# An output bias added inside the projection's PSUM bank instead of on the residual by GpSimd

## The chip, the cores and the metric

The kernel runs on one core of a Trainium2 chip. The metric is the device time of one execution in microseconds. The core has five engines with queues of their own: TensorE (PE in the profile, its weight loads apart as PEld), VectorE (DVE), ScalarE (ACT), GpSimd (POOL) and SyncE (SP), which here only issues DMAs.

## The reference

One transformer layer over 32 batches of 128 tokens with 256 features: a cross attention with 16 heads of 16 features, and a mixture of 8 experts of which each token takes 2, both as additions to a residual.

```python
x = x + _L0_xcond_ref(_layernorm(x), ctx, ctx, tau[:, None], delta, Wq, bq, Wk, bk, Wv, bv, Wo, bo)
x = x + _L0_ffn_ref(_layernorm(x), router_w, w_gate, w_up, w_down)

# in _L0_xcond_ref, after q, k, v with their biases:
scores = einsum('blhe,bshe->bhls', qh, kh) * tau[:, None, None, :] + delta[:, None, None, :]
out = einsum('bhls,bshd->blhd', softmax(scale * scores), vh).reshape(B, L, D)
return out @ Wo.T + bo
```

The last line is the one that the change is about: the output bias `bo`, one row of 256 values that is the same for all tokens. The kernel puts the value bias into the same row (`bo + Wo bv`), since the softmax weights of a token sum to one.

## The kernel before

The residual stream stays in SBUF as `X1`, 32 blocks of 128 partitions (tokens of a batch) by 256 columns. The work has two parts. The attention part (until about 375 us) runs over 128 steps `loc`, four to a batch (`j = loc % 4`) and eight to a pair of batches (`s = loc % 8`), unrolled 32 at a time (`attention_blocks`), with two of the four blocks of 32 in a hardware loop. Each engine goes through the same steps with its own list of what it does in each, and the engines meet at semaphores; the order within an engine is the order in the code. The expert part (from about 395 us) runs over 72 tiles of routed rows and has nothing of the change in it. In the attention part GpSimd, beside norms, also splits the experts' weights into a high and a low part (L767) and scatters the routed rows (L727).

Products are made in the rounded type fp32r, each as three: high times high, high times low, low times high (`SPLIT`). The work of one batch on the way that the change touches:

- TensorE (`project`, L1265): at s = 1 and s = 5, for the batch `bl = (loc - 9) // 4`, waits for `ont_ready` (the transposed attention output, high part by ScalarE in L1074, low part by VectorE in L869) and makes 2 x 3 products of 128 rows by 256 columns into bank 7, then signals `wo_done`. Even batches fall on s = 1, where it stands ahead of the fill of that step (the transposes of the context, L1240, which wait for VectorE's L912); odd ones on s = 5, where it stands behind the fill (twelve products of the K projection, L1247). Behind both comes L1348 (a transpose of the row maxima) and then the scores of the next step, L1187, L1193, L1199 and L1206, of which L1206 waits for ScalarE's L1046. The fills go on until batch 27's projection; the last four batches have none beside them.
- VectorE at j = 2 (L827): waits for `wo_done` and `x_biased`, adds bank 7 to the batch's block of `X1`, then takes the statistics of the second norm (L830, L836).
- GpSimd at j = 2: three small steps (L710, L712, L715) make rstd and shift of that norm; ScalarE's L1098 applies them (`XP`), and TensorE transposes the result (L1336).
- GpSimd at s = 7 (L762): for the pair of batches whose first norm ScalarE has just applied (`xn_ready`), adds the bias row `bo_all`, which is the same on all partitions, to both blocks of `X1`, and signals `x_biased`. It is queued ahead of the last L767 of a block of 16 steps, of the first norm's rstd (L746 to L752), and of the next L710.
- At the start, TensorE makes `Wo bv` in bank 7 (L1276), VectorE adds it to `bo_all` (L819) and signals `bias_ready`; behind that in VectorE's queue are the statistics of the next pair (L849, L853) and the low part of the first tokens (L912).

`sel` is a constant of fp32r ones and zeros that the scores use: `sel[p, i, :]` is 1 where `p % 32 == i`, else 0. `PADH` is 32.

Of the kernel before, what the change touches and what calls it, by code (L numbers as in the profile page):

```python
# [66 lines left out]
def build(nc, x, ctx_in, tau, delta, Wq, bq, Wk, bk, Wv, bv, Wo, bo, router, w_gate, w_up, w_down, out):  # L67
# [8 lines left out]
    with ExitStack() as stack:  # L76
# [64 lines left out]
        at += G * P  # L141
        NMT = W[:, at:at + P]
        at += P
        QB = sb("QB", [P, 2, KC, 2, UT])
        AT = sb("AT", [P, 2, 2, G * P])
        before = AT[:, 0, 0, 0:P]
# [78 lines left out]
        ln1_stats = sem("ln1_stats")  # L225
        ln1_rstd = sem("ln1_rstd")
        xn_ready = sem("xn_ready")
        x_biased = sem("x_biased")
        pj_filled = sem("pj_filled")
        pj_free = sem("pj_free")  # L230
        max_found = sem("max_found")
# [306 lines left out]
        def bank(i):  # L538
            return PS[:, i, :]
# [135 lines left out]
        @block.gpsimd  # L675
        def _(pool):
            def const(ins):
                ins.then_inc(pool_const, 1)

            const(pool.memset(ident[:, :], 0.0))  # L680
            const(pool.memset(before, 1.0))
            const(pool.memset(minus_half[:, :], -0.5))
            const(pool.memset(PAD[:, :], 0.0))
            const(pool.memset(NM[:, :, :], 0.0))
            const(pool.iota(expert_i[:, :], [[1, NE]], base=0, channel_multiplier=0))
            const(pool.iota(base_i[:, :], [[REG, NE]], base=0, channel_multiplier=0))
            const(pool.iota(out_rows[:, :], [[0, 2], [L, NB]], base=0, channel_multiplier=1))
            const(pool.iota(j_i[:, :], [[P, NB]], base=0, channel_multiplier=0))
            const(pool.iota(t_i[:, :], [[1, NT]], base=0, channel_multiplier=0))
            pool.wait_ge(pool_const, 10)  # L690
            const(pool.affine_select(out=ident[:, :], in_=ident[:, :], compare_op=ALU.not_equal, fill=1.0,
                                     base=0, pattern=[[-1, P]], channel_multiplier=1))
            const(pool.affine_select(out=before, in_=before, compare_op=ALU.is_gt, fill=0.0,
                                     base=0, pattern=[[1, P]], channel_multiplier=-1))
            const(pool.iota(PAD[:, D + 1:D + 2].bitcast(I32), [[0, 1]], base=TOK, channel_multiplier=1))
            const(pool.memset(V[:, :, :, :, :], 0.0))
            pool.wait_ge(pool_const, 14)
            const(pool.memset(V[:, :, :, :, E:E + 1], 1.0))

            def step(it, loc):  # L700
                ul, s, j, w = loc // 8, loc % 8, loc % G, loc % 16

                if j == 2:
                    bl = (loc - 10) // G
                    if inside(it, BPI, bl, NB):
                        pool.wait_ge(ln2_step, it * BPI * 3 + 3 * (bl + 1))
                        if inside(it, BPI, bl - 1, NB):
                            pool.wait_ge(xp_ready, it * BPI + bl)
                        pass_waits(pool)
                        pool.tensor_scalar(rstd2[:, :], mv2[:, 1:2], LN_EPS, None, ALU.add).then_inc(ln2_rstd, 1)  # L710
                        pool.wait_ge(ln2_rstd, it * BPI * 3 + 3 * bl + 1)
                        pool.tensor_tensor(rstd2[:, :], rstd2[:, :], minus_half[:, 0:1], ALU.pow).then_inc(ln2_rstd, 1)  # L712
                        pool.wait_ge(ln2_rstd, it * BPI * 3 + 3 * bl + 2)
                        pass_waits(pool)
                        pool.tensor_scalar(shift2[:, :], mv2[:, 0:1], rstd2[:, 0:1], -1.0, ALU.mult, ALU.mult  # L715
                                           ).then_inc(ln2_rstd, 1)

                if w in SCATTER_AT:
                    i = SCATTER_AT[w]
                    gl = (loc - 32 - w) // 16  # L720
                    if inside(it, GPI, gl, NG):
                        bl = RB * gl + i
                        pool.wait_ge(route_step, it * GPI * NR + NR * (gl + 1))
                        pool.wait_ge(xp_copied, it * BPI * 2 + 2 * (bl + 1))
                        pass_waits(pool)
                        for k in range(2):
                            pool.indirect_dma_start(  # L727
                                routed[:, :], bass.IndirectOffsetOnAxis(ap=slot[:, gl % 2, i, k:k + 1].bitcast(U32), axis=0),
                                XP[:, bl % RING, k, :], None).then_inc(scattered[bl % RING], 16)

                if j == 3:
                    bl = (loc - 11) // G
                    if inside(it, BPI, bl, NB):
                        pool.wait_ge(xp_ready, it * BPI + bl + 1)
                        pass_waits(pool)
                        pool.tensor_copy(XP[:, bl % RING, 1, 0:D], XP[:, bl % RING, 0, 0:D]).then_inc(xp_copied, 1)
                        pool.tensor_copy(XP[:, bl % RING, :, D + 1].bitcast(I32),
                                         out_rows[:, :].rearrange("p (k b) -> p k b", k=2)[:, :, bass.ds(it * BPI + bl, 1)]
                                         .rearrange("p k o -> p (k o)")).then_inc(xp_copied, 1)

                if s == 0 and inside(it, UPI, ul + 2, NU):
                    pool.wait_ge(ln1_stats, it * UPI * 4 + 4 * (ul + 3))
                    if inside(it, UPI, ul + 1, NU):
                        pool.wait_ge(xn_ready, it * UPI * UB + UB * (ul + 2))
                    pass_waits(pool)
                    pool.tensor_scalar(ln_rstd[:, :], ln_mv[:, :, 1], LN_EPS, None, ALU.add).then_inc(ln1_rstd, 1)  # L746
                    pool.wait_ge(ln1_rstd, it * UPI * 3 + 3 * (ul + 2) + 1)
                    pool.tensor_tensor(ln_rstd[:, :], ln_rstd[:, :], minus_half[:, :], ALU.pow).then_inc(ln1_rstd, 1)
                    pool.wait_ge(ln1_rstd, it * UPI * 3 + 3 * (ul + 2) + 2)
                    pass_waits(pool)  # L750
                    for b in range(UB):
                        ins = pool.tensor_scalar(ln_shift[:, b:b + 1], ln_mv[:, b, 0:1], ln_rstd[:, b:b + 1], -1.0,  # L752
                                                 ALU.mult, ALU.mult)
                    ins.then_inc(ln1_rstd, 1)

                if s == 7 and inside(it, UPI, ul + 2, NU):
                    pool.wait_ge(xn_ready, it * UPI * UB + UB * (ul + 3))
                    if isinstance(it, int) and it * UPI + ul + 2 == 0:
                        pool.wait_ge(bias_ready, 1)
                    for b in range(UB):  # L760
                        xb = X1[:, bass.ds((it * (UPI * UB) + UB * (ul + 2) + b) * D, D)]
                        pool.tensor_tensor(xb, xb, bo_all[:, :], ALU.add).then_inc(x_biased, 1)  # L762

                if 10 <= w and inside(it, 2, loc // 16, NE):
                    i = w - 10
                    pool.wait_ge(high_ready, (it * 2 + loc // 16) * 6 + i + 1)
                    pool.tensor_tensor(split_chunk(1, i), w_raw[:, i * CHW:(i + 1) * CHW],  # L767
                                       split_chunk(0, i).bitcast(F32), ALU.subtract).then_inc(low_ready, 1)

            attention_blocks(pool, step)  # L770
            experts_pool(pool)

        @block.vector
        def _(dve):
# [34 lines left out]
            def step(it, loc):  # L809
                ul, s, j, w = loc // 8, loc % 8, loc % G, loc % 16  # L810

                if isinstance(it, int) and it == -1 and loc == SPI // 2 + 1:
# [4 lines left out]
                                           odd_head[:, :].unsqueeze(2).to_broadcast([P, 2, NB]), ALU.mult))  # L817
                    dve.wait_ge(bias_turned, 1)
                    dve.tensor_tensor(bo_all[:, :], bank(7)[:, 0:D], bo_all[:, :], ALU.add).then_inc(bias_ready, 1)  # L819

                if j == 2:
                    bl = (loc - 10) // G
                    if inside(it, BPI, bl, NB):
                        dve.wait_ge(wo_done, it * BPI + bl + 1)
                        dve.wait_ge(x_biased, it * BPI + bl + 1)
                        xb = X1[:, bass.ds((it * BPI + bl) * D, D)]
                        dve.tensor_tensor(xb, bank(7)[:, 0:D], xb, ALU.add).then_inc(ln2_step, 1)  # L827
                        dve.wait_ge(ln2_step, it * BPI * 3 + 3 * bl + 1)
# [320 lines left out]
        def _(pe):  # L1149
# [109 lines left out]
            def project(it, loc):  # L1259
                bl = (loc - 9) // G  # L1260
                if inside(it, BPI, bl, NB):
                    pe.wait_ge(ont_ready, it * BPI + bl + 1)
                    for k in range(KC):
                        for i, (a, c) in enumerate(SPLIT):
                            ins = pe.matmul(bank(7)[:, 0:D], ONT[a][:, k, :], WoT[c][:, k, :],  # L1265
                                            start=(k == 0 and i == 0), stop=(k == KC - 1 and i == 2))
                    ins.then_inc(wo_done, 1)

            def step(it, loc):
# [111 lines left out]
```

## Time and profile before

| | us |
|---|---|
| median of three runs | 804.31 |
| lowest and highest | 803.37, 804.98 |
| the profiled execution | 802.85 |
| its span | 801.1 |
| TensorE busy in it | 693.3 |
| VectorE, ScalarE, GpSimd busy | 400.7, 334.7, 350.7 |

The page gives the busy time of each engine over the span, the span in 40 slices of 20 us, and groups of instructions by line. A group of TensorE instructions is labelled by the rows and columns of the array that it uses (128*128, 32*128). Matmuls are pipelined: a start is recorded, an end is modelled, so the distance from start to start tells what one costs in a stream, and its duration is longer than that. Idle time in brackets stands before the row's first instruction, with the one that ended it; "issue" means that the engine waited for nothing that the profile shows. The span starts with the first instruction, and all times in rows count from there.

### The profile page before, as it was taken

How to read it: one execution, taken by the hardware profiler on the slowest of the kernel's cores; microseconds unless marked ns; L12 is line 12 of the kernel's file. 1: busy time of each engine (PE TensorE's matmuls, PEld its weight loads, DVE VectorE, ACT ScalarE, POOL GpSimd, SP SyncE). 2: the span in 40 equal slices, each digit the busy share in tenths (PEclk: the TensorE clock that was granted, in tenths of full speed). 3: DMA queues.
4: the chain of work that ended last, by engine and by line, in shares of the span. 5: the costliest groups of instructions: out<-in, count | busy, mean ns of one | idle time of the engine just before them, and what ended most of it. 6: DMA issues, size and time to landing. Idle time of an engine off the chain costs nothing. (4 is left out here: it accounts for less than half of the span.)

```text
span 801.1 us, 21198 instructions
## 1 busy us (share of the span) xinstructions
PE 693.3 (87%) x6795; PEld 601.7 (75%) x6796; DVE 400.7 (50%) x959; ACT 334.7 (42%) x648; POOL 350.7 (44%) x531
## 2 busy tenths in 40 slices
PE   4799999997999999974099999999999799999930
PEld 3688888886888888863088888888888688888820
DVE  4366676765667677654334444443434244444410
ACT  2366666665676767561033323232323123232200
POOL 3135457575475757565403323233323233333430
PEclk9799999998999999996599999999999899999985
DMA  4224445463618181714593454536364533333227
GB/s 141 83 65 181 138 176 196 155 218 128 217 55 310 48 293 40 277 42 119 138 346 57 94 165 98 161 53 204 59 198 98 150 52 56 53 58 58 28 33 216
DMA packets 54538, 105.26 MB, mean 131 GB/s; under 512 B 6456, under 2 KB 44608, under 8 KB 50752
## 3 DMA queue, kind: packets, MB, share of 16 engines
q1 hardware_dynamic: 29952, 74.20, 26.2%
q0 software_dynamic: 13440, 17.90, 13.5%
q10 hardware_dynamic: 11072, 12.14, 5.6%
q8 instruction: 50, 0.82, 0.4%
q14 instruction: 24, 0.20, 0.1%
HBM read 57.99 MB, written 50.43 MB: 135 GB/s over the span
## 5 line engine op out<-in xcount | busy, mean ns | idle before, releaser
L371 POOL DMA_INDIRECT sums<-V,META x72 | 111.7, 1551 | 257.1 <-issue 214.8
L495 PE MATMUL PS<-W,XST_high 128*128 x576 | 187.4, 407 | 0.0
L429 DVE TENSOR_TENSOR w_raw<-PS,w_raw 128x512 f32<-128x512 f32 x72 | 49.8, 692 | 174.4 <-ACT w_raw L403 174.4
L495 PEld LDWEIGHTS PS<-W,XST_high 128*128 128x128 f32 x576 | 104.7, 192 | 19.3
L521 PE MATMUL PS<-W,HST_high 128*128 x576 | 112.9, 294 | 6.5 <-DVE V L444 6.3
L403 ACT ACTIVATE w_raw<-PS 128x512 f32<-128x512 f32 x72 | 43.1, 599 | 173.3 <-PE PS L495 173.3
L495 PE MATMUL PS<-W,XST_low 128*128 x288 | 114.1, 396 | 0.0
L1064 ACT ACTIVATE AT<-PS,delta_col 128x1024 f32<-128x1024 f32 x64 | 71.4, 1116 | 62.9 <-PE PS L1206 61.5
L521 PEld LDWEIGHTS PS<-W,HST_high 128*128 128x128 f32 x576 | 89.2, 191 | 7.3 <-issue 7.1
L860 DVE TENSOR_REDUCE NM<-PS 128x8 f32<-128x1024 f32 x64 | 78.0, 1219 | 17.5 <-PE PS L1199 16.3
L521 PE MATMUL PS<-W,HST_low 128*128 x288 | 81.7, 284 | 0.0
L727 POOL DMA_INDIRECT routed_rows<-XP,slot x64 | 64.3, 1004 | 33.0 <-issue 18.9
L1187 PE MATMUL PS<-QB,Kt 32*128 32x256 f32 x512 | 73.2, 403 | 3.6 <-issue 3.6
L1193 PE MATMUL PS<-Kt,QB 32*128 32x128 f32 x1024 | 75.0, 285 | 0.0
L396 ACT ACTIVATE XST_high<-PS 128x256 fp32r<-128x256 f32 x72 | 27.7, 385 | 103.6 <-PE PS L482 102.6
L767 POOL TENSOR_TENSOR W<-w_raw,W 128x512 fp32r<-128x512 f32 x48 | 61.3, 1282 | 13.9 <-ACT W L1143 13.8
L495 PEld LDWEIGHTS PS<-W,XST_low 128*128 128x128 f32 x288 | 54.9, 191 | 12.2
L1193 PEld LDWEIGHTS PS<-Kt,QB 32*128 32x128 f32 x1024 | 62.6, 187 | 0.1
L1247 PE MATMUL PS<-W 128*128 128x256 f32 x384 | 56.5, 299 | 3.5 <-DVE QB L901 1.8
L360 POOL COPY META<-XP 128x2 int32<-128x2 int32 x72 | 53.0, 736 | 7.7 <-DMA XP<-routed_rows 7.7
L1247 PEld LDWEIGHTS PS<-W 128*128 128x128 f32 x384 | 50.1, 199 | 7.4 <-DVE W L912 3.2
L521 PEld LDWEIGHTS PS<-W,HST_low 128*128 128x128 f32 x288 | 55.0, 191 | 0.0
(163 smaller groups left out, 1289.7 us busy)
## 6 DMA issues: line engine op xcount, KB each, us to landing
split_weights<-W SPq DMA_DIRECT2D x14, 1536.0 KB
W<-split_weights SPq DMA_DIRECT2D x14, 1536.0 KB, 8.5
XP<-routed_rows ACTq DMA_DIRECT2D x72, 129.0 KB, 2.1
X<-in_x_dram SPq DMA_DIRECT2D x16, 256.0 KB, 2.8
CTX<-in_ctx_dram SPq DMA_DIRECT2D x16, 256.0 KB, 3.5
w_raw<-in_L_ffn_w_gate_dram SPq DMA_DIRECT2D x8, 512.0 KB
w_raw<-in_L_ffn_w_up_dram SPq DMA_DIRECT2D x8, 512.0 KB
w_raw<-in_L_ffn_w_down_dram SPq DMA_DIRECT2D x8, 512.0 KB
```

Source lines behind the costliest of these rows:

```text
L360: pool.tensor_copy(META[:, t % TPI, :].bitcast(I32), XS[:, t % TPI, D:PW].bitcast(I32)).then_inc(meta_ready, 1)
L371: pool.indirect_dma_start(sums[:, :], bass.IndirectOffsetOnAxis(ap=META[:, t % TPI, 1:2].bitcast(U32), axis=0), YS[:, t % TPI, :], None, c ...
L429: dve.tensor_tensor(HS[:, t % 2, :], bank(2 * (t % 2) + 1), SG[:, t % 2, :], ALU.mult).then_inc(h_ready, 1)
L495: ins = pe.matmul(bank(2 * (t % 2) + n), XST[a][:, t % 2, k * P:(k + 1) * P], W[:, bass.ds(w0 + (b * EW + (2 * k + n) * F), F)], start=(k ...
L521: ins = pe.matmul(bank(6)[:, 0:D], HST[a][:, t % 2, c * P:(c + 1) * P], W[:, bass.ds(w0 + (b * EW + GUW + c * D), D)], start=(c == 0 and i ...
L727: pool.indirect_dma_start(routed[:, :], bass.IndirectOffsetOnAxis(ap=slot[:, gl % 2, i, k:k + 1].bitcast(U32), axis=0), XP[:, bl % RING, k ...
L767: pool.tensor_tensor(split_chunk(1, i), w_raw[:, i * CHW:(i + 1) * CHW], split_chunk(0, i).bitcast(F32), ALU.subtract).then_inc(low_ready, 1)
L860: dve.tensor_reduce(NM[:, 2 * h:2 * h + 2, 0:G], PS[:, 0:2, :].rearrange("p r (g s) -> p r g s", g=G), AX.X, ALU.max, negate=True).then_in ...
L1064: act.activation(AT[:, (m - 1) % 2, :, :].rearrange("p r t -> p (r t)"), PS[:, 2:4, :].rearrange("p r t -> p (r t)"), ACT.Exp, scale=SCALE ...
L1187: pe.matmul(bank(2 + r)[:, 2 * c * P:2 * (c + 1) * P].rearrange("p (n l) -> p n l", n=2), Kt[group(m - 1, r), ou, c, ot], QB[group(m - 1, ...
L1193: pe.matmul(bank(r)[:, (2 * c + n) * P:(2 * c + n + 1) * P], QB[group(m, r), nu, c, n, nt], Kt[group(m, r), nu, c, nt], start=(c == 0 and ...
L1247: ins = pe.matmul(bank(5)[:, c * UT:(c + 1) * UT], wt[a][:, k, c * P:(c + 1) * P], src[b][:, k, :], start=(k == 0 and i == 0), stop=(k == ...
```

## The change

The bias row is no longer added to the residual. GpSimd's two additions per pair of batches go, and with them the semaphore `x_biased` and VectorE's wait for it. At the start VectorE makes two more rows: it copies `bo_all` to `bo_split` on partitions 0 to 63 in the rounded type, and then puts `bo_all` less that rounded value on partitions 32 to 63. In each projection TensorE first makes one more product, of 64 rows: `sel[0:64, 0, :]`, which has ones on partitions 0 and 32 and zeros elsewhere, times `bo_split[0:64, :]`. That puts the high and the low part of the bias on all 128 tokens in bank 7, and the six products add onto it. The new product stands behind the wait for `ont_ready`; in the first projection TensorE also waits for `bias_ready` at 3.

```diff
@@ sb
+        bo_split = W[:, at:at + D]
+        at += D
@@ semaphores
-        x_biased = sem("x_biased")
@@ gpsimd
-                if s == 7 and inside(it, UPI, ul + 2, NU):
-                    pool.wait_ge(xn_ready, it * UPI * UB + UB * (ul + 3))
-                    if isinstance(it, int) and it * UPI + ul + 2 == 0:
-                        pool.wait_ge(bias_ready, 1)
-                    for b in range(UB):
-                        xb = X1[:, bass.ds((it * (UPI * UB) + UB * (ul + 2) + b) * D, D)]
-                        pool.tensor_tensor(xb, xb, bo_all[:, :], ALU.add).then_inc(x_biased, 1)
@@ vector
                     dve.tensor_tensor(bo_all[:, :], bank(7)[:, 0:D], bo_all[:, :], ALU.add).then_inc(bias_ready, 1)
+                    dve.wait_ge(bias_ready, 1)
+                    dve.tensor_copy(bo_split[0:2 * PADH, :], bo_all[0:2 * PADH, :]).then_inc(bias_ready, 1)
+                    dve.wait_ge(bias_ready, 2)
+                    low = slice(PADH, 2 * PADH)
+                    dve.tensor_tensor(bo_split[low, :], bo_all[low, :], bo_split[low, :].bitcast(F32), ALU.subtract
+                                      ).then_inc(bias_ready, 1)
...
                         dve.wait_ge(wo_done, it * BPI + bl + 1)
-                        dve.wait_ge(x_biased, it * BPI + bl + 1)
@@ tensor
                     pe.wait_ge(ont_ready, it * BPI + bl + 1)
+                    if isinstance(it, int) and it * BPI + bl == 0:
+                        pe.wait_ge(bias_ready, 3)
+                    pe.matmul(bank(7)[:, 0:D], sel[0:2 * PADH, 0, :], bo_split[0:2 * PADH, :], start=True, stop=False)
                     for k in range(KC):
                         for i, (a, c) in enumerate(SPLIT):
                             ins = pe.matmul(bank(7)[:, 0:D], ONT[a][:, k, :], WoT[c][:, k, :],
-                                            start=(k == 0 and i == 0), stop=(k == KC - 1 and i == 2))
+                                            start=False, stop=(k == KC - 1 and i == 2))
```

## Rows read from the trace of the kernel before

**Rows 1.** The page: busy us (share) xinstructions, and TensorE's busy tenths in 40 slices.
```profile
PE 693.3 (87%) x6795; PEld 601.7 (75%) x6796; DVE 400.7 (50%) x959; ACT 334.7 (42%) x648; POOL 350.7 (44%) x531
...
PE   4799999997999999974099999999999799999930
```

**Rows 2.** Waits of TensorE, 60 to 340 us: us in total, times, longest us.
```profile
PE PS L1187 <- issue: 3.6, 1, 3.6
PE PS L1240 <- DVE W L912: 2.9, 11, 0.3
PE PS L1206 <- ACT W L1046: 2.9, 7, 0.4
PE PS L1265 <- DVE W L869: 2.4, 8, 0.3
```

**Rows 3.** Groups by line, whole span: busy us, mean ns, idle before and its releasers.
```profile
L762 POOL TENSOR_TENSOR X<-X,bo_all 128x256 f32<-128x256 f32 (+1 forms) x32 | 22.6, 727 | 15.5 <-ACT XN L1108 12.8 <-DVE bo_all L819 2.7
...
L827 DVE TENSOR_TENSOR X<-PS,X 128x256 f32<-128x256 f32 (+1 forms) x32 | 13.6, 424 | 19.1 <-PE PS L1265 19.0
...
L815 DVE COPY bv_rep<-bv_col 128x256 f32<-128x256 f32 x1 | 0.3, 263 | 0.0
```

**Rows 4.** Timeline of TensorE, an odd batch: start us, us, engine, line, what, count.
```profile
211.98 0.88 PE L1265 MATMUL PS<-W 128*128 128x256 f32 x6
212.70 0.27 PE L1348 MATMUL PS<-ident,NM 128*128 128x128 f32 x1
212.90 0.48 PE L1187 MATMUL PS<-QB,Kt 32*128 32x256 f32 x2
...
213.22 0.38 PE L1187 MATMUL PS<-QB,Kt 32*128 32x256 f32 x2
...
213.43 0.38 PE L1187 MATMUL PS<-QB,Kt 32*128 32x256 f32 x2
```

**Rows 5.** Waits of all engines, 100 to 400 us: the weight loads' for nothing shown.
```profile
PEld PS L1187 <- issue: 11.2, 44, 3.9
...
PEld PS L1290 <- issue: 5.3, 26, 0.4
```

**Rows 6.** Timeline of TensorE, two even batches: projection, then the context's transposes.
```profile
153.90 0.97 PE L1265 MATMUL PS<-W 128*128 128x256 f32 x6
155.21 0.66 PE L1240 MATMUL PS<-ident,CTX 128*128 128x128 f32 x4 [0.34 <-DVE W L912]
...
221.03 0.98 PE L1265 MATMUL PS<-W 128*128 128x256 f32 x6 [0.31 <-DVE W L869]
222.22 0.65 PE L1240 MATMUL PS<-ident,CTX 128*128 128x128 f32 x4 [0.21 <-DVE W L912]
```

**Rows 7.** Timeline of TensorE at the end of the attention part, without fills.
```profile
343.77 0.98 PE L1265 MATMUL PS<-W 128*128 128x256 f32 x6 [0.78 <-DVE W L869]
...
366.42 0.44 PE L1336 MATMUL PS<-ident,XP 128*128 128x128 f32 x2 [1.84 <-ACT XP L1098]
...
368.21 1.63 PE L1265 MATMUL PS<-W 128*128 128x256 f32 x6
```

**Rows 8.** Timeline: the start (VectorE, TensorE), and a wait of VectorE for itself.
```profile
18.82 0.69 DVE L912 TENSOR_TENSOR W<-PS,W 128x512 fp32r<-128x512 f32 x1
...
19.57 0.66 PE L1240 MATMUL PS<-ident,CTX 128*128 128x128 f32 x4 [1.42 <-DVE W L912]
...
218.71 0.25 DVE L853 BATCH_NORM_AGGREGATE ln_mv<-ln_stats 128x2 f32<-128x6 f32 x2 [0.15 <-DVE ln_stats L849]
```

**Rows 9.** Timeline of GpSimd and ScalarE behind a pair of additions.
```profile
222.02 1.41 POOL L762 TENSOR_TENSOR X<-X,bo_all 128x256 f32 x2
...
225.38 0.23 POOL L710 TENSOR_SCALAR rstd<-mv 128x1 f32<-128x1 f32 x1
...
226.45 0.27 POOL L715 TENSOR_SCALAR shift<-mv,rstd 128x1 f32<-128x1 f32 x1 [0.21 <-POOL rstd L712]
...
226.93 0.60 ACT L1098 ACTIVATE XP<-X,shift,rstd 128x256 f32 x1 [0.18 <-POOL shift L715]
```

## The prediction

> **What bounds the kernel now.** The profiled execution took 802.85 us, of which 801.1 us are the span; the median of the three runs is 804.31 us. I form the sum against the 802.85 us and carry it to the median by adding the difference of 1.46 us. I read first the page's busy times and slices [rows 1]: TensorE matmuls cover 87% of the span, and in the attention part (slices 3 to 17, each 20 us) nearly every slice is at nine tenths or more, while VectorE, ScalarE and GpSimd stand at half or below over the span. The reader is to see two blocks of dense TensorE work with a hole between them (slices 18 to 20). Everything that the change touches lies in the first block, so the second is only shifted. Next, the list of waits of TensorE between 60 and 340 us [rows 2]: 2.9 + 2.9 + 2.4 us of waits for other engines, and one stop of 3.6 us that no engine ended. So 280 us hold some 12 us of visible idling: what lands on TensorE here is paid in full, except where it falls directly ahead of one of these few waits; what leaves another engine is worth something only if it shortens one of them.
>
> **Removed: 32 additions on GpSimd and one wait on VectorE.** The additions take 0.727 us each, 22.6 us in all, yet nothing is listed as waiting for them; VectorE's addition L827, which also waited for them, sat idle 19.1 us and 19.0 of these went to the projection L1265 [rows 3]. So on the direct path they cost nothing. They cost something through GpSimd's order. At 222.02 us two of them run for 1.41 us, and everything behind them is late: the first step of the second norm's rstd, L710, starts only at 225.38, its third step L715 ends at 226.72, and ScalarE's L1098 starts at 226.93 after 0.18 us of idling for it [rows 9]. ScalarE's queue in this place is what ends TensorE's wait at L1206, which comes 7 times in the list with up to 0.4 us [rows 2]. With GpSimd 1.4 us earlier, 0.18 us of the chain goes each time; after that ScalarE's own earlier work is late next, so no more than that. I count 7 x 0.18 = 1.3 us as the most and take -1.0 us; below it the end is 0, above it the whole 2.9 us.
>
> **Added on TensorE: one product per batch, 32 in all.** It streams 256 columns as the six products of L1265 do. Those six begin at 211.98 and the next instruction at 212.70, so one slot is 0.12 us [rows 4]. That is the least that the new one can take where TensorE doesn't wait. But it isn't of their form. Their label is 128*128; its weights are 64 rows, so it would read 64*128. The trace has no such product between two of 128 rows. The nearest rows are the changes to and from 32 rows or 32 columns. From L1348 (128*128) to L1187 (32*128) the starts lie 0.20 us apart instead of 0.12, and the first pair of L1187 then lasts 0.32 us to the next pair's start (212.90 to 213.22) where the following one needs 0.21 [rows 4]: a loss of 0.08 + 0.11 = 0.19 us. The weight loads say the same from another side: in front of L1187 the load sat idle for (11.2 - 3.9) / 43 = 0.17 us each time, with nothing to wait for, and in front of L1290, which follows the products of 32 columns, for 5.3 / 26 = 0.20 us [rows 5]; between two loads of the same form such idling isn't there. I take 0.17 us for each change of form, and two of them for each new product, into it and out of it. The ends are 0 and 0.20 us. I take the value near the upper end because it is from the only rows in which the form changes; the lower end would need a half-height product to be handled as a full one.
>
> The Trainium skill, "TensorEngine Tiling (Array Packing)", section "Key Properties", says that changing the tiling mode, not just the tile, drains the TensorE, and its section "Tiling Modes" lists 64x128 as a mode of its own. The rows show the break at 32 rows and at 32 columns; whether 64 rows make one too, none shows. By the rule each new product pays its slot and two drains, which makes the sum of this forecast; without it the sum is that of rival B.
>
> *Odd batches (step s = 5).* The product comes behind the twelve of the K projection's fill, L1265 starts without idling, and L1348 follows without idling [rows 4]. All is paid: 0.12 + 2 x 0.17 = 0.46 us. Batches 1 to 27 run beside fills: 14 x 0.46 = 6.4 us. The later chain (L827, the statistics, GpSimd, L1098, L1336) begins at the projection and moves along with TensorE, so it makes no new wait.
>
> *Even batches (s = 1).* Here the projection sits in a hole: behind it the context transposes wait for VectorE's L912, which 11 times took 2.9 us, or 0.26 us each [rows 2], and L912's chain starts ahead of the projection. There are two forms [rows 6]. At 221.03 TensorE has waited 0.31 us for L869 already, so it is empty, the change into the new form costs nothing more, and 0.12 + 0.17 = 0.29 us is added; the wait behind shows 0.21 us. At 153.90 it comes without a wait, 0.46 us is added, and the wait behind shows 0.34 us. The shown wait counts from the end of the last product. A product lasts 0.88 - 5 x 0.12 = 0.28 us from start to end [rows 4], but without a wait the next starts 0.12 us after it, so the true cover is 0.16 us larger: 0.37 against 0.29, and 0.50 against 0.46. Some rounds will have less, and I charge 14 x 0.03 = 0.4 us. If that cover were gone, these would cost 14 x 0.38 = 5.3 us.
>
> *Batches 28 to 31* have no fill beside them. The first three follow a wait for L869 (0.78 us at 343.77), so 0.29 us each; nothing covers it, since the chain through ScalarE's XP (1.84 us of waiting at 366.42) starts at the projection. The last runs in 1.63 us instead of 0.98, so I take 0.6 us for it [rows 7]. Sum 1.5 us.
>
> **Added on VectorE, once, at the start.** Behind L819 come a copy of 64 rows to the rounded form and a subtraction, each behind a wait for its forerunner. Copy: as L815, 0.26 us [rows 3]; subtraction: as L827, the same kind with the same 256 columns, 0.42 us [rows 3]; and 0.15 us for each wait for VectorE's own last result, as in front of L853 [rows 8]. Together 1.0 us. Queued behind them on VectorE are the statistics, and then L912 at 18.82, for which TensorE waits 1.42 us at 19.57 [rows 8]. That stretch is a relay, so the whole 1.0 us is paid; the least is 0.
>
> TensorE's new wait for the split bias is met some 30 us earlier and costs nothing. The stop of 3.6 us [rows 2] I leave as it is.
>
> **The sum.** +6.4 + 0.4 + 1.5 + 1.0 - 1.0 = +8.3 us. 802.85 + 8.3 = 811.2 us for a profiled run, and 804.3 + 8.3 = 812.6 us for the median.
>
> **The rivals.**
> *B: no break at 64 rows.* The product costs its slot alone: 14 x 0.12 + 3 x 0.12 + 0.2 + 1.0 - 1.0 = +2.2 us, 806.5 us; without the start's term 805.5. For it: half height isn't quarter height, and no row shows it. Against it: both changes of form that the trace has show the break.
> *C: the cover on even batches fails.* VectorE's L827 is freed 0.29 to 0.46 us later, and L912 for the context, behind it in the queue, feeds the next fill. If TensorE then waits there, or if the break is nearer 0.25 us, the 5.3 us are added: +13.2 us, 817.5 us. Against it: at the fill there is slack in most rounds, since its waits don't appear in the list [rows 2].
> *D: not slower.* It takes B's product and a larger gift from GpSimd: with 1.4 us less ahead of L710, ScalarE's queue runs early enough that L1206's 2.9 us and L1265's 2.4 us of waits all go. Then 2.2 + 1.0 - 5.3 = -2.1 us, 802.2 us. It decides where ScalarE moves by over 0.4 us in each round instead of 0.18 us [rows 2, 9]. Against it: ScalarE idled only 0.18 us for GpSimd there.
>
> **How the numbers follow.** Forecast 0.70, B 0.15, C 0.10, D 0.05. The range for 8 in 10 runs from B's low end, 805.5, to C, 817.5 us. A measurement of this kernel can tell some 0.2% (1.6 us) from no change. Faster by more is D alone, 0.03; within 0.2% is the rest of D and B's low end, 0.08; slower is the remainder, 0.89.
>
> **What would show it.** Right: the new products labelled 64*128, L1265's first load idle some 0.17 us behind them and the new load idle as long ahead, odd projections some 0.46 us longer up to L1348, even ones with L912's wait gone, L1206's wait down from 0.4 to about 0.25 us. Loads without idling would mean B; a wait at the fill L1247 or a wait for L912 of the old length behind a later projection, C; L1206's wait gone, D. At the start, L912 near 19.8 us instead of 18.82. What would make it wrong: the 3.6 us stop changing its size, or a break at 64 rows of another size than at 32.

## The result, and the profile after

The changed kernel took 813.37 us (812.4 to 814.63) against 804.0 us (803.37 to 804.98) before: a ratio of 1.0116, with a 95% interval of 1.0099 to 1.0134. That is +9.4 us, slower; forecast were 812.6 us and +8.3 us. The profiled execution of it has a span of 811.7 us against 801.1.

The page of the changed kernel, busy times:

```profile
PE 703.1 (87%) x6827; PEld 606.8 (75%) x6828; DVE 399.6 (49%) x961; ACT 334.3 (41%) x648; POOL 328.2 (40%) x499
```

TensorE has 32 more instructions and 9.8 us more busy time, GpSimd 32 fewer and 22.5 us less: GpSimd gave up more than twice what TensorE took on, and the kernel is slower.

The groups by line over the whole span (busy us, mean ns, idle before):

```profile
L1263 PE MATMUL PS<-W 64*128 64x256 f32 x32 | 12.6, 393 | 5.6 <-DVE W L867 5.2
...
L825 DVE TENSOR_TENSOR X<-PS,X 128x256 f32<-128x256 f32 (+1 forms) x32 | 13.6, 424 | 30.2 <-PE PS L1266 30.1
```

L1263 is the new product, L1266 the six old ones (L1265 before), L825 was L827. VectorE now sits idle 30.2 us for the projection instead of 19.1 [rows 3]: it is what waits for the slower bank, not what makes it slow.

**An odd batch.** TensorE's timeline before (the fill, which [rows 4] leave out, and the product of the next step's values that ends the scores):

```profile
210.47 1.67 PE L1247 MATMUL PS<-W 128*128 128x256 f32 x12
...
214.36 0.41 PE L1221 MATMUL PS<-AT,V 128*32 128x128 f32 x6
```

and the same batch of the changed kernel, from the fill to the scores:

```profile
213.86 1.68 PE L1245 MATMUL PS<-W 128*128 128x256 f32 x12
215.47 0.38 PE L1263 MATMUL PS<-W 64*128 64x256 f32 x1
215.78 0.98 PE L1266 MATMUL PS<-W 128*128 128x256 f32 x6
216.59 0.27 PE L1349 MATMUL PS<-ident,NM 128*128 128x128 f32 x1
```

From the fill's start to the transpose of the maxima it was 212.70 - 210.47 = 2.23 us and is 216.59 - 213.86 = 2.73 us: 0.50 us more for one product. It goes in three pieces. The product starts 1.61 us behind the fill's start, where L1265 started after 1.51 (0.10). L1266 starts 0.31 us behind the product instead of one slot of 0.12 (0.19 more), and the six need 0.81 us instead of 0.72 (0.09). Add the slot of 0.12 and the sum is 0.50.

**An even batch.** Before, from the token transposes (XN) to the context transposes, with the starts 155.21 and 222.22 in [rows 6]:

```profile
153.16 0.63 PE L1240 MATMUL PS<-ident,XN 128*128 128x128 f32 x4
...
220.09 0.63 PE L1240 MATMUL PS<-ident,XN 128*128 128x128 f32 x4
```

Changed, a batch of each of the two forms:

```profile
155.69 0.63 PE L1238 MATMUL PS<-ident,XN 128*128 128x128 f32 x4
156.43 0.38 PE L1263 MATMUL PS<-W 64*128 64x256 f32 x1
...
157.74 0.66 PE L1238 MATMUL PS<-ident,CTX 128*128 128x128 f32 x4
...
223.98 0.63 PE L1238 MATMUL PS<-ident,XN 128*128 128x128 f32 x4
224.92 0.38 PE L1263 MATMUL PS<-W 64*128 64x256 f32 x1 [0.31 <-DVE W L867]
...
226.10 0.65 PE L1238 MATMUL PS<-ident,CTX 128*128 128x128 f32 x4
```

The distance was 2.05 and 2.13 us and is 2.05 and 2.12. The product costs nothing in these two. The list of TensorE's waits between 60 and 340 us (total, times, longest) shows where it went:

```profile
PE PS L1185 <- issue: 3.7, 1, 3.7
PE PS L1204 <- ACT W L1044: 2.6, 7, 0.4
PE PS L1263 <- DVE W L867: 2.3, 8, 0.3
PE PS L1245 <- issue: 0.4, 1, 0.4
```

The wait of the context transposes, 2.9 us in [rows 2], has left the list. The stop that no engine ends is 3.7 us as it was 3.6, and there is a second, small one in the last of the fills. L1206's wait (now L1204) is 2.6 instead of 2.9 us.

### The profile page after: what moved, and what is told of

Its sections match the earlier page's. It is cut to its first block and busy times, and to the rows that moved or that the text cites. A ratio compares the mean times of both kernels' runs of the same rounds, so it can differ in the third digit from the quotient of the medians.

```text
span 811.7 us, 21188 instructions
## 1 busy us (share of the span) xinstructions
PE 703.1 (87%) x6827; PEld 606.8 (75%) x6828; DVE 399.6 (49%) x961; ACT 334.3 (41%) x648; POOL 328.2 (40%) x499
## 5 line engine op out<-in xcount | busy, mean ns | idle before, releaser
L496 PEld LDWEIGHTS PS<-W,XST_high 128*128 128x128 f32 x576 | 103.9, 190 | 19.1
L1185 PEld LDWEIGHTS PS<-QB,Kt 32*128 32x128 f32 x512 | 44.2, 185 | 14.6 <-issue 13.4
```

The source lines that it names most:

```text
L496: ins = pe.matmul(bank(2 * (t % 2) + n), XST[a][:, t % 2, k * P:(k + 1) * P], W[:, bass.ds(w0 + (b * EW + (2 * k + n) * F), F)], start=(k ...
L1185: pe.matmul(bank(2 + r)[:, 2 * c * P:2 * (c + 1) * P].rearrange("p (n l) -> p n l", n=2), Kt[group(m - 1, r), ou, c, ot], QB[group(m - 1, ...
```

## A measure that one trace gives

The later runs were timed on chips where runs of one kernel scattered by some 2% (796.35 to 814.68 us for the kernel before on one of them), so their intervals are 0.3 to 0.7% wide on each side, as much as many of the effects. In the traces, though, the ten batches taken here, all at the full granted clock, repeat to a few hundredths of a microsecond (the changed kernel and e11, the same program from the second block on: 104.78 and 104.83 us). So beside each timed ratio I give the length of the same ten batches: from the token transposes behind the loop's stop to those five pairs later. The first of these starts are 220.09 and 223.98, shown above; here are the last ones before and changed, and both of the run without the product (e4, below):

```profile
323.46 0.63 PE L1240 MATMUL PS<-ident,XN 128*128 128x128 f32 x4
```

```profile
328.76 0.64 PE L1238 MATMUL PS<-ident,XN 128*128 128x128 f32 x4
```

```profile
219.03 0.63 PE L1238 MATMUL PS<-ident,XN 128*128 128x128 f32 x4
...
321.44 0.63 PE L1238 MATMUL PS<-ident,XN 128*128 128x128 f32 x4
```

That makes 323.46 - 220.09 = 103.37 us before, 328.76 - 223.98 = 104.78 us changed, and 102.41 us without the product. All runs:

| run | timed ratio to before (95%) | ten batches, us |
|---|---|---|
| before | 1 | 103.37 |
| changed | 1.0116 (1.0099 to 1.0134) | 104.78 |
| e1, full height | 1.0048 (1.0009 to 1.0086) | 102.93 |
| e2, 32 rows | 1.0109 (1.0072 to 1.0146) | 104.81 |
| e3, no bias at all | 1.0032 (0.9999 to 1.0065) | 102.40 |
| e4, no product | 0.9992 (0.9958 to 1.0026) | 102.41 |
| e5, even batches only | 1.0050 (1.0016 to 1.0084) | 102.65 |
| e6, odd batches only | 1.0129 (1.0071 to 1.0187) | 104.87 |
| e7, twice side by side | 1.0172 (1.0105 to 1.0240) | 105.48 |
| e8, at both ends | 1.0317 (1.0250 to 1.0384) | 108.19 |
| e9, moved, 64 rows | 1.0113 (1.0072 to 1.0154) | 105.06 |
| e10, moved, 32 rows | 1.0094 (1.0052 to 1.0136) | 104.86 |
| e11, start moved | 1.0141 (1.0084 to 1.0197) | 104.83 |
| e12, even batches at full height | 0.9959 (0.9919 to 0.9998) | 102.70 |

## The experiments

**e1: is it the form?** Theory: two changes of the array's form cost more than the product. Rival: a seventh product costs this whatever its height.

```diff
+            dve.memset(bo_split[2 * PADH:P, :].bitcast(F32), 0.0).then_inc(rest_zero, 1)
...                  # the semaphore, and TensorE's wait for it in the first projection
-                    pe.matmul(bank(7)[:, 0:D], sel[0:2 * PADH, 0, :], bo_split[0:2 * PADH, :], start=True, stop=False)
+                    pe.matmul(bank(7)[:, 0:D], sel[:, 0, :], bo_split[:, :], start=True, stop=False)
```

> The new product over all 128 rows instead of 64 (rows 64 to 127 of bo_split are zero, so the sum is the same); nothing else differs from the changed kernel. Theory (a change of form costs about 0.17 to 0.19 us, twice per product): the two breaks go, an odd batch pays only a slot of 0.12 us, and of the 9.4 us that the change cost some 14 x 0.38 + 1.3 = 6.6 us come back: 806.5 to 807.5 us, label 128*128, no idling of L1265's first load. Rival (a seventh product behind the semaphore costs 0.5 us whatever its height, or the loss is elsewhere): 813 us, as the changed kernel.

Its timeline, an odd batch (L1266 is the new product, L1269 the six, L1352 the transpose of the maxima):

```profile
210.97 1.67 PE L1247 MATMUL PS<-W 128*128 128x256 f32 x12
212.48 0.28 PE L1266 MATMUL PS<-W 128*128 128x256 f32 x1
212.60 0.88 PE L1269 MATMUL PS<-W 128*128 128x256 f32 x6
213.32 0.27 PE L1352 MATMUL PS<-ident,NM 128*128 128x128 f32 x1
```

The same product over twice the rows takes its slot of 0.12 us and no more: 2.35 us from the fill to the transpose, against 2.23 before and 2.73 with 64 rows. The ten batches take 102.93 us, 1.85 us less than the changed kernel, and 0.52 us more than without a product (five odd batches at 0.10). The rival has fallen. The median of this kernel was 809.15 us beside 804.27 of before on its chip, above the 806.5 to 807.5 expected; the interval of the ratio is wide enough for both.

**e2: does the number of rows matter?**

```diff
-                    pe.matmul(bank(7)[:, 0:D], sel[0:2 * PADH, 0, :], bo_split[0:2 * PADH, :], start=True, stop=False)
+                    pe.matmul(bank(7)[:, 0:D], sel[0:PADH, 0, :], bo_split[0:PADH, :], start=True, stop=False)
```

> The new product over 32 rows only (high part of the bias; the low part is left out of the sum). Theory (every change of form costs the same): 813.4 us within 1 us, 0.50 us per odd batch as with 64 rows. Rival (the break depends on how many rows stay in use): a different cost per odd batch, 1 to 3 us in all either way.

104.81 us for the ten batches against 104.78 with 64 rows, and a median of 813.82 us. Going to 32 rows and back costs what going to 64 rows and back costs, which is why the rows of the kernel before could be used as the price.

**e3 and e4: what the removal gives, and what the start costs.**

```diff
 # e3: the kernel before without its additions
-                        pool.tensor_tensor(xb, xb, bo_all[:, :], ALU.add).then_inc(x_biased, 1)
-                        dve.wait_ge(x_biased, it * BPI + bl + 1)
...
 # e4: the changed kernel without its product
-                    pe.matmul(bank(7)[:, 0:D], sel[0:2 * PADH, 0, :], bo_split[0:2 * PADH, :], start=True, stop=False)
```

> The kernel before without GpSimd's 32 additions and VectorE's wait for them; the output bias is left out of the computation. This shows what the removal is worth alone. Theory: 0.3 to 1.0 us faster than before (the wait for ScalarE's row maxima, L1206 before, goes from 2.9 to about 2.6 us as in the changed kernel). Rival (GpSimd's relief is worth more and hides part of the product's cost): 2 to 5 us faster, 799 to 802 us.

> The changed kernel without its new product: GpSimd's additions gone, the split rows made at the start, the output bias left out of the projections. Against the run without any bias this is the start's term alone. Theory: 0.8 us slower than that run (L910's low part of the first tokens stands 2.29 us behind the bias row's sum instead of 1.48), so 803.8 to 804.5 us. Rival (the start's term is hidden): equal to that run.

The timed runs can't tell the two from before or from each other (1.0032 and 0.9992, each with 0.3% on both sides). The ten batches can: 102.40 and 102.41 us, 0.97 us less than before. So GpSimd's relief is real and worth 0.19 us per pair. It comes in the pair whose L762 stands in [rows 9], and where it comes is not where I put it. TensorE's timeline before, the transposes of the attention output and of XP behind [rows 9], and then the same two in e4:

```profile
226.92 0.61 PE L1330 MATMUL PS<-ident,OT 128*128 128x128 f32 x4
227.59 0.44 PE L1336 MATMUL PS<-ident,XP 128*128 128x128 f32 x2
```

```profile
225.87 0.61 PE L1328 MATMUL PS<-ident,OT 128*128 128x128 f32 x4
226.32 0.38 PE L1334 MATMUL PS<-ident,XP 128*128 128x128 f32 x2
```

The two stood 0.67 us apart and stand 0.45 us apart. L1336 was waiting for ScalarE's L1098, which ended at 227.53, and no bracket says so: the wait is shorter than the overlap of the four transposes ahead, whose modelled ends reach to 227.53 as well. So TensorE lost 0.22 us here in every second pair without an entry in the list of waits; another 0.08 us goes at L1206, and the other pairs give 0.1 us or less, but for the last of the five with 0.25. Early pairs gain nothing: the third to the seventh pair's token transposes lie 81.0 us apart before and 81.2 us in e4. The nine pairs from there on take 191.8 us before and 190.1 in e4, 1.7 us less. The rival, 2 to 5 us, is not borne out.

**e5 and e6: even or odd.** The product in one kind of batch alone; GpSimd adds the other kind's bias.

```diff
+                    if bl % 2 == 0:        # e6: == 1
                         pe.matmul(bank(7)[:, 0:D], sel[0:2 * PADH, 0, :], bo_split[0:2 * PADH, :], start=True, stop=False)
 # in gpsimd, the additions as before, but
-                    for b in range(UB):
+                    for b in (1,):         # e6: (0,)
...                  # VectorE's wait and the start flags follow
```

> The half-height product in even batches alone (projection ahead of the fill, at s = 1); the odd batches' bias is added by GpSimd as before, one addition per pair. Theory (the hole behind the even projection covers product and breaks): start 0.8 us, batches 28 and 30 together 0.6 us, GpSimd's relief -0.2 us: 805.2 us, 0.1 to 0.2% over before. Rival (even batches pay too): 14 x 0.3 to 0.5 us more, 809 to 812 us.

> The half-height product in odd batches alone (projection behind the fill, at s = 5); GpSimd adds the even batches' bias. Theory: 14 x 0.50 = 7.0 us, batches 29 and 31 together 0.9 us, start 0.8 us, relief -0.2 us: 812.5 us. Rival (both kinds pay alike): 808 to 809 us.

102.65 us with the product in the five even batches, 104.87 us with it in the five odd ones: 2.2 us, or 0.44 us for each odd batch more than for an even one. The even ones hide it, the odd ones pay. The medians, 807.37 and 813.5 us beside 805.2, stand in that order; e5's is 2 us above what was expected, and in its profiled run TensorE's clock was granted at 0.932 on average instead of 0.944.

**e7 and e8: is the cost at the change, or in the product?** A second product, side by side with the first or behind the six.

```diff
 # e7
+                    pe.matmul(bank(7)[:, 0:D], sel[0:2 * PADH, 0, :], bo_split[0:2 * PADH, :], start=False, stop=False)
 # e8, behind the loop over the six
+                    ins = pe.matmul(bank(7)[:, 0:D], sel[0:2 * PADH, 0, :], bo_split[0:2 * PADH, :], start=False, stop=True)
```

> The half-height product made twice, one right behind the other, in every projection (the bias counts double in the sum). Theory (the cost is at the change of form): the second costs its slot of 0.12 us, 14 odd ones 1.7 us, the last four 0.5 us, the even ones 0 to 1.7 us since their cover is used up: 815.6 to 817.3 us. Rival (each half-height product is slow in itself): 14 x 0.5 us and more, over 820 us.

> The half-height product ahead of the six and once more behind them (the bias counts double in the sum), so four changes of form per projection. Theory: the second costs 0.50 us again, in odd batches 7.0 us, in the last four 1.9 us, in even ones, whose cover is used up by the first, up to 14 x 0.45 = 6.3 us: 824 to 829 us. Rival (the second one costs only its slot): 815.6 to 817.3 us, as with both side by side.

An odd batch of e7, its fill having started at 215.21, and one of e8, with its fill at 221.79:

```profile
216.80 0.38 PE L1263 MATMUL PS<-W 64*128 64x256 f32 x1
217.02 0.28 PE L1264 MATMUL PS<-W 64*128 64x256 f32 x1
217.23 0.98 PE L1267 MATMUL PS<-W 128*128 128x256 f32 x6
218.04 0.27 PE L1350 MATMUL PS<-ident,NM 128*128 128x128 f32 x1
```

```profile
223.40 0.38 PE L1263 MATMUL PS<-W 64*128 64x256 f32 x1
223.71 0.98 PE L1266 MATMUL PS<-W 128*128 128x256 f32 x6
224.62 0.38 PE L1268 MATMUL PS<-W 64*128 64x256 f32 x1
224.93 0.33 PE L1350 MATMUL PS<-ident,NM 128*128 128x128 f32 x1
```

A second product of the same form beside the first adds 2.83 - 2.73 = 0.10 us. The same product away from it adds 3.14 - 2.73 = 0.41 us up to the transpose and a further 0.06 us behind it. The medians, 817.89 and 827.16 us on the same chip, lie 9.3 us apart. The cost is of changes, not of small products. In e8 the ten batches take 3.4 us more than in the changed kernel, which is more than the five odd ones' 2.4 us: the hole of the even ones was used up.

**e9 and e10: put the product where the form changes anyway.** Behind the transpose of the maxima stand the scores' products of 32 rows.

```diff
-                    pe.matmul(... start=True, stop=False)          # ahead of the six
+                if loc % 4 == 1:                                    # behind the transpose, end of the step
+                        pe.matmul(bank(7)[:, 0:D], sel[0:2 * PADH, 0, :], bo_split[0:2 * PADH, :], start=False, stop=True).then_inc(wo_done, 1)
...                  # the six begin with start=True and signal nothing
 # e10: PADH in place of 2 * PADH
```

> The half-height product moved behind L1349, the transpose of the row maxima, so that it stands ahead of the scores' products of 32 rows, where the form changes in any case. Measured in the trace by the five pairs of batches behind the loop's stop (start of the token transposes to the same of the fifth pair later): 103.37 us before, 104.77 us changed, 102.39 us changed without the product. Theory (the cost is one of changes): per batch one added change instead of two, 0.12 + 0.17 to 0.19 = 0.3 us, but in all ten batches, since the even ones have left their cover: 105.2 to 105.6 us; odd batches 0.3 instead of 0.5 us. Rival (the product of fewer rows is slow in itself, 0.4 to 0.5 us): 106.5 us or more.

> The same place, with a product over 32 rows (high part of the bias; the low part is left out of the sum). Its form is that of the scores that follow, so no change of form is added. Theory: 0.12 us for each of the ten batches, 103.6 us for the five pairs, and 3 to 4 us less in the whole run than the changed kernel. Rival (slow in itself): as with 64 rows or more, over 105 us.

e10's timeline, an odd batch: six products, transpose, new product (L1354), values, and the transposes of XP in the next step:

```profile
214.73 0.88 PE L1263 MATMUL PS<-W 128*128 128x256 f32 x6
215.45 0.27 PE L1346 MATMUL PS<-ident,NM 128*128 128x128 f32 x1
215.65 0.38 PE L1354 MATMUL PS<-W 32*128 32x256 f32 x1
...
217.22 0.65 PE L1219 MATMUL PS<-AT,V 128*32 128x128 f32 x16
...
...
220.10 0.44 PE L1334 MATMUL PS<-ident,XP 128*128 128x128 f32 x2 [0.17 <-ACT XP L1096]
```

From the transpose to the values it was 214.36 - 212.70 = 1.66 us before and is 1.77 us: 0.11 us, the bare slot. In e9, with 64 rows there, it is 1.96 us (219.08 to 221.04), so 0.30 us, a slot and one change. In place the theory holds for both. But the ten batches take 104.86 and 105.06 us; for e10 I had expected 103.6. The second theory of this pair was missing: `wo_done` now comes behind the moved product. In e10 VectorE's L825 starts 1.45 us behind the six's first start instead of 1.02 us (213.00 against 211.98 before), and the chain from it through GpSimd and ScalarE ends at TensorE's L1334, which waits. Waits of TensorE in e10, 60 to 340 us, that the changed kernel doesn't have:

```profile
PE PS L1245 <- DVE W L910: 1.8, 6, 0.4
PE PS L1334 <- ACT XP L1096: 1.6, 9, 0.2
```

And the even batches pay now, too: the wait of the context transposes for L910 is back in the list with 2.9 us in 11 times, as it was before. So for ten batches the move gave back 5 x 0.39 = 1.95 us in the odd ones, lost 5 x 0.11 = 0.55 us in the even ones, whose product has left the hole, and lost 1.5 us more. The two new waits show 1.1 us of this in these ten batches. That a later `wo_done` causes them is read from the order of the queues; no run changed it alone. In the changed kernel the product stands ahead of the six and delays `wo_done` and TensorE alike, which is why these don't appear there.

**e11: the start.** VectorE's two instructions moved to the first block's step 5.

```diff
-                    dve.tensor_copy(bo_split[0:2 * PADH, :], ...)   # behind the sum of the bias row
+                if isinstance(it, int) and it == 0 and loc == 5:
+                    dve.tensor_copy(bo_split[0:2 * PADH, :], ...)   # with the subtraction and both waits
```

> The changed kernel with VectorE's copy and subtraction that make the split rows moved from the start to the first block's step 5, where nothing waits for them. Theory: L910 for the first tokens stands 1.5 us behind the bias row's sum again instead of 2.29 us; 0.4 to 0.8 us of it reaches the second pair's transposes: 812.6 to 813.0 us, too little for the timed runs, to be read in the trace. Rival (hidden): the second pair's transposes at the same distance from the bias row's sum as in the changed kernel.

This run didn't settle its question. The two instructions cost VectorE the time forecast. Its queue before and changed, from the sum of the bias row to the low part of the tokens (18.82 in [rows 8]), with TensorE's wait:

```profile
17.34 0.42 DVE L819 TENSOR_TENSOR bo_all<-PS,bo_all 128x256 f32<-128x256 f32 x1 [3.80 <-PE PS L1276]
```

```profile
16.78 0.42 DVE L812 TENSOR_TENSOR bo_all<-PS,bo_all 128x256 f32<-128x256 f32 x1 [3.80 <-PE PS L1277]
17.24 0.28 DVE L814 CAST W<-bo_all 64x256 fp32r<-64x256 f32 x1
17.56 0.41 DVE L817 TENSOR_TENSOR W<-bo_all,W 32x256 fp32r<-32x256 f32 x1
...
19.07 0.66 DVE L910 TENSOR_TENSOR W<-PS,W 128x512 fp32r<-128x512 f32 x1
...
19.79 1.12 PE L1238 MATMUL PS<-ident,CTX 128*128 128x128 f32 x4 [2.19 <-DVE W L910]
```

From the sum's start to the context transposes it was 2.23 us and is 3.01 us: 0.78 us. In e11 it is 2.12 us. But what of it lasts can't be read from e11, since in this stretch the granted clock isn't the same from run to run. From the first to the second pair's token transposes it was 15.64 us before, 16.04 changed, and 17.69 in e11, which has less work there than the changed kernel but a lower clock, as the windows of the changed kernel and of e11 show (length, busy us and count of each engine, granted clock, DMA share, GB/s):

```profile
24.00:28.00 4.00, 2.25 (x14) 1.95 (x14) 2.56 (x8) 0.00 (x0) 0.00 (x0) 1.00 0.20 60
```

```profile
24.00:28.00 4.00, 2.32 (x11) 2.33 (x12) 2.53 (x8) 0.00 (x0) 0.93 (x2) 0.50 0.01 2
```

1.00 is the full clock of 2.4 GHz, 0.50 is 1.2 GHz.

The kernel without any bias (e3) tells more, since behind its context transposes TensorE's work took as long as in the changed kernel: 1.1 us for these transposes, then 2.93, 1.7 and 1.7 us for the three fills in both. They stand 2.53 us behind the token transposes in e3 (16.65 to 19.18) and 3.25 us in the changed kernel (16.54 to 19.79). From there to the second pair's token transposes it is 12.78 us in e3 (to 31.96) and 12.79 us in the changed kernel (to 32.58). So the start's term is 0.7 to 0.8 us and reaches the second pair whole. Against the kernel before only 0.40 us show there (15.64 and 16.04), because that kernel's second fill took 2.93 us at 25.94 where the changed kernel's took 1.70 us at 27.00. That is luck with the clock.

**e12: a version meant to beat both.** The product at full height, in even batches alone, where the hole hides it; GpSimd adds the odd batches' bias; the split rows made as in e11.

```diff
+                    if bl % 2 == 0:
+                        pe.matmul(bank(7)[:, 0:D], sel[:, 0, :], bo_split[:, :], start=True, stop=False)
+                    for b in (1,):    # in gpsimd
...                  # with the rest of e1, e5 and e11
```

> A version meant to beat both: full-height product in even batches alone, where the hole covers it; GpSimd adds the odd batches' bias, one addition per pair; the split rows made in the first block's step 5. Theory: the five pairs take 102.6 us (GpSimd's relief is kept by 0.7 of 1.0 us and no product is paid), the whole run 0.5 to 1.5 us less than before: 803 to 804 us. Rival (even batches' product isn't free at full height, or half of GpSimd's load still makes TensorE wait): 103.4 us or more for the five pairs, no gain.

The median was 801.76 us beside 805.46 of before, a ratio of 0.9959 with an interval of 0.9919 to 0.9998. The ten batches take 102.70 us (327.17 less 224.47), 0.67 us less than before. These 0.67 us are what the traces show. The 3.7 us between the medians are more than its parts explain, and the interval ends just below 1. The spans of the two profiled runs, 800.5 and 801.1 us, prove nothing either: the attention part of e12 ended later (its last routing products start at 382.39 instead of 378.47 us, behind a first part with the clock at half for longer), and the expert part, which is the same in both, took 418.1 us instead of 422.6.

## Why the prediction was right, and where it was off

The direction, the range and the main mechanism held; the sum was 1.1 us short. That it came so close is partly luck, as some terms were off in opposite directions: GpSimd's relief was 0.7 us larger than forecast, and a stop that no term stood for cost 0.7 us.

- *The product in odd batches, 0.46 us.* Measured 0.50 us in the timeline: 7.0 us for 14 instead of 6.4. The price of a change of form, 0.17 us taken from [rows 5], was a little low: (0.50 - 0.12) / 2 = 0.19 us, which is what the starts in [rows 4] had given. The rule of the Trainium skill in "TensorEngine Tiling (Array Packing)", section "Key Properties", that a change of mode drains TensorE, agrees with the trace: 64 rows between 128 break the stream (0.38 us), 128 between 128 don't (e1), and two of 64 side by side break it once (e7). The loads in front of the new product and of L1266 sat idle some 0.13 us each (they start at 215.47 and 215.78), not the 0.17 us given as a sign, so that idling understates the price. Rival B, a bare slot at 64 rows, fell with the odd batches' 0.50 us, and e1 shows that the height alone makes the difference.
- *Even batches, 0.03 us each, 0.4 us in all.* Nothing was added in the two forms shown and in ten more, and 0.7 us in the other two: in the third pair the context transposes stood 2.11 us behind the token transposes before and 2.43 after, in the tenth, behind the loop's stop and at half clock, 2.62 and 2.98. In e5 and in e2 the same two lose as much, in e6, which has no product there, they don't. The pipeline's 0.16 us added to the shown wait was needed for that: 0.21 + 0.16 covers 0.29, while 0.21 alone would not. Rival C fell.
- *The last four batches, 1.5 us.* The projection of batch 28 moved from 343.77 to 350.24, and the last products of the routing from 378.47 to 386.89, by TensorE's timelines of before and after:

```profile
378.47 0.21 PE L1306 MATMUL PS<-Mb,before_b 128*128 128x32 bf16 x1 [2.56 <-DVE Mb L947]
```

```profile
350.24 0.38 PE L1263 MATMUL PS<-W 64*128 64x256 f32 x1 [0.78 <-DVE W L867]
...
386.89 0.21 PE L1307 MATMUL PS<-Mb,before_b 128*128 128x32 bf16 x1 [2.56 <-DVE Mb L945]
```

  8.42 - 6.47 = 1.95 us, but this isn't all the product's. From batch 28's projection to 29's and from there to 30's it was 8.94 us and is 9.25 each, 0.3 us for each product as forecast. The other 1.35 us, with the products of batches 30 and 31 in them, fall where the clock is at half for part of the time. e4 without any product took 35.8 us from batch 28's projection (341.72) to the last products of the routing (377.53), against 34.7 us before, at a mean granted clock of 0.75 against 0.83 (0.82 in the changed kernel). How much of the 1.35 us is the product's stays open.
- *GpSimd's relief, -1.0 us.* The mechanism was half right. I saw L762 hold up L710 and with it ScalarE, and priced it by 0.18 us of shown waiting at L1098. The runs show 1.7 us, and most of it at a place that I took for free, the transposes of XP. I had read "no bracket" as "no wait". The sign given for it, L1206's wait down from 0.4 to 0.25 us, didn't come: the longest is still 0.4 us, and the total fell by 0.3. It still stays far from rival D's 5.3 us.
- *The start, 1.0 us.* 0.78 us up to the context transposes. It reached the second pair whole, but half of it was hidden there by a difference of the clock (e11).
- *What is left.* From the first token transposes (17.10 before, 16.54 after) to the end of the attention part the changed kernel lost 8.42 + 0.56 = 9.0 us in the profiled runs. The odd batches are 7.0 us of it, the two even ones 0.7, the last four batches 1.95, the start 0.4, GpSimd's relief -1.7. Another 0.7 us is a stop in the fill of batch 27, which the kernel before doesn't have and the forecast has no term for. The first of its twelve products starts at 338.58:

```profile
339.39 1.57 PE L1245 MATMUL PS<-W 128*128 128x256 f32 x11 [0.44 <-issue]
```

  L1263 follows at 340.89, 2.31 us behind the fill's start instead of 1.61. e1, e2 and e11 have the same stop, e4, e6, e7 and e8 don't. As e1 has it, the product's form isn't its cause, and no run shows what is. With it the sum is 9.05 us. The other 1.6 us of the 10.6 between the two spans lie ahead of and behind this stretch: -0.6 us ahead of it, and 2.2 us in the expert part, which the change doesn't touch. From the last routing products to the end of the span this part took 422.6 us before, 424.8 us changed, and between 416.8 and 424.8 us in all fourteen traces, so the 2.2 us can't be put down to the change.

## What to carry to other kernels

A product's price is its place in the stream: a small one between two large ones cost 0.50 us, four times its slot, and the same one padded with zeros to full height cost 0.12 us. Where a bound engine has holes, put added work there (here the even batches), and before moving it ask which hole it leaves and who waits for its result: e10 saved the changes of form and lost as much elsewhere. Taking work off an engine that nothing is listed as waiting for was still worth something here, 1.7 us, but far less than the work that replaced it cost on the engine that sets the time.

## What the runs showed that I had not expected

A wait of TensorE shorter than the overlap of its pipeline leaves no bracket in the timeline: 0.22 us in every second pair between L1330 and L1336 could be seen only as a distance of starts (0.67 instead of 0.45 us). And the granted clock in the first 40 us differed between runs of nearly the same program (1.00 or 0.50 at 24 to 28 us), which moved the second pair by 1.65 us (16.04 and 17.69), more than the start's term that e11 was to measure. The expert part, the same in all runs, differed by up to 8 us from trace to trace.
